# Two-head parts in the last two half-steps of attention, and statistics of x at other places in the conditioning

**Trace summary.** How to read it: one execution, slowest core, us unless ns; L and a number is a source line. 1 busy time by engine, 2 the same in 40 slices (tenths; PEclk the granted TensorE clock), 3 DMA queues, 4 the chain that set the end, 5 groups by cost and what they waited for, 6 DMA issues and landing times. The chain is left out here.

```text
span 913.3 us, 16961 instructions; the slowest of 8 cores (900.4 to 913.3 us)
## 1 busy us (share of the span) xinstructions
PE 687.1 (75%) x5329; PEld 352.6 (39%) x5329; DVE 660.8 (72%) x1374; ACT 538.5 (59%) x685; POOL 257.0 (28%) x246
## 2 busy tenths in 40 slices
PE   1226773345779999999975878899999998386776
PEld 0113432213545433333342566543333335154464
DVE  3568948777776999999327467699999944787532
ACT  4877871146744598777853623457777785254422
POOL 1113226446634004000003923400720000544433
PEclk9657696567979999999997997999999999677897
DMA  8995000040033101000003003210100000301000
GB/s 247 335 308 173 38 1 1 1 147 4 1 121 95 36 2 37 2 2 2 2 2 149 1 14 135 79 36 1 37 2 2 2 2 2 149 1 41 1 1 13
DMA packets 18614, 50.80 MB, mean 56 GB/s; under 512 B 3920, under 2 KB 10973, under 8 KB 15966
## 3 DMA queue, kind: packets, MB, share of 16 engines
q1 hardware_dynamic: 18520, 49.70, 16.5%
q10 hardware_dynamic: 8, 0.00, 0.0%
HBM read 45.16 MB, written 4.47 MB: 54 GB/s over the span
## 5 line engine op out<-in xcount | busy, mean ns | idle before, releaser
L2914 ACT ACTIVATE arena<-ps 128x1024 f32<-128x1024 f32 x256 | 247.9, 1022 | 74.0 <-PE ps L2768 73.2
L2862 DVE TENSOR_REDUCE arena<-ps 128x1 f32<-128x512 f32 x448 | 275.8, 682 | 9.5 <-PE ps L2738 7.3
L2784 PE MATMUL ps<-arena 128*32 128x256 f32 x2048 | 158.6, 390 | 3.3 <-issue 1.2
L2738 PE MATMUL ps<-arena 48*128 48x512 bf16 x480 | 150.4, 380 | 1.1 <-DVE arena L2859 0.8
L2768 PE MATMUL ps<-arena 49*128 49x512 bf16 x512 | 114.7, 381 | 4.8 <-ACT arena L2914 4.7
L2738 PEld LDWEIGHTS ps<-arena 48*128 48x128 bf16 x480 | 40.7, 93 | 122.6 <-issue 118.2
L2067 POOL TENSOR_TENSOR arena<-arena,neghalf 128x4 f32<-128x4 f32 (+1 forms) x12 | 16.9, 1405 | 238.5 <-DVE arena L2033 130.5
L163 ACT ACT_TABLE_LOAD x15 | 19.2, 1283 | 98.6 <-PEq L3000 22.4
L2201 PE MATMUL ps<-arena,w 128*128 128x512 bf16 (+1 forms) x244 | 62.2, 420 | 13.7 <-DVE arena L2193 13.5
L2784 PEld LDWEIGHTS ps<-arena 128*32 128x32 f32 x2048 | 43.4, 108 | 69.2 <-issue 63.8
L1455 PE MATMUL ps<-ident,arena 128*128 128x128 f32 x108 | 20.7, 352 | 49.1 <-DVE arena L1350 18.3
(11 more groups left out here) (392 smaller groups left out, 1217.0 us busy)
## 6 DMA issues: line engine op xcount, KB each, us to landing
arena<-in_ada_w SPq DMA_DIRECT2D x6, 1536.0 KB, 22.8
arena<-in_w SPq DMA_DIRECT2D x9, 1024.0 KB, 10.8
arena<-qk SPq DMA_DIRECT2D x72, 64.0 KB, 2.3
qk<-arena SPq DMA_DIRECT2D x16, 256.0 KB, 2.2
arena<-in_cond_w SPq DMA_DIRECT2D x1, 3584.0 KB, 14.0
arena<-in_w SPq DMA_DIRECT2D x3, 768.0 KB, 7.1
arena<-in_ada_w SPq DMA_DIRECT2D x1, 1792.0 KB, 10.4
arena<-in_w SPq DMA_DIRECT2D x7, 256.0 KB, 18.8
```

What stands on the lines that cost most here:

```text
L2738: return nc.tensor.matmul(m.ps[:, bank:bank + BANK], q_st[rows, s, j // 2, q * P:(q + 1) * P], k_st[rows, s, j // 2, half * BANK:(half + 1 ...
L2784: mm = nc.tensor.matmul(m.ps[32 * j:32 * j + 32, PV_BANK + cols.start:PV_BANK + cols.stop], v_st[:, h // 2 % 2, t, j, :], prob[:, step % S ...
L2862: nc.vector.tensor_reduce(maxes[:, h % 2, col, half:half + 1], m.ps[:, bank:bank + BANK], AX.X, ALU.max).then_inc(maxed.sem, 1)
L2914: nc.scalar.activation(prob[:, step % SLOTS, 2 * r:2 * r + 2, :].rearrange("p j n -> p (j n)"), m.ps[:, (2 + 2 * r) * BANK:(4 + 2 * r) * B ...
```

**Timings so far.**

- time, median of 3 runs: 912.53 us
- the profiled execution's own time: 914.83 us
- span of its slowest core: 913.3 us (all cores 900.4 to 913.3)
- busy: TensorE, VectorE, ScalarE: 687.1, 660.8, 538.5 us
- exp over 128x1024 (L2914), both layers: 256 instructions, 247.9 us
- reductions of row scores (L2862), both layers: 448 instructions, 275.8 us
- first and last exp of layer 1 start at: 304.3 and 464.2 us

**Computes.**

```
def _bitlinear(x, w, nw, b=None):
    xn = x * rsqrt(mean(x**2, -1, keepdims=True) + 1e-8) * nw
    xq, wq = _act_quant(xn), _weight_quant(w)     # wq = clip(round(w * s), -1, 1) / s, s = 1 / mean(|w|)
    return xq @ wq.T if b is None else xq @ wq.T + b

cc = silu(c)
h = _bitlinear(cc, wa0, na0)
h = _hgrn_mlp(h, wa1, na1, wa2, na2)
h = _bitlinear(h, wa3, na3, ba3)
h = _rmsnorm(h, wr, 1e-6)
params = _bitlinear(h, wa4, na4, ba4)             # 1536 x 1536
mx = _layernorm(x) * (1 + sc_msa) + s_msa         # needs the mean and variance of each row of x
...
attn = softmax(einsum('blhd,bmhd->bhlm', q, k) * HD ** -0.5, axis=-1)      # 16 heads, HD = 16, 1024 keys
out = einsum('bhlm,bmhd->blhd', attn, v) @ Wproj + bproj
```

**Change tried.** The last two halves (6 and 7) are split in two parts of four steps. A part does two of the four heads, and a step of it takes two key tiles: exp instructions, key scores and value products keep their number and shape. Each part has its own maxima, with a transpose, a read and stores of their own, and its own output, read from PSUM at its end. The outputs of two parts, each with two partial sums, are combined in the turning product, by a matmul with a constant that adds two blocks of rows, in place of the transpose. From step 36 on the row scores are spread at 3.5 units a step in place of 4, and so end at step 54 in place of 52. In the conditioning, the sums over tiles 4 to 7 of x stand earlier and the statistics made from them stand after the first two shifts of the large weight; the sums over the gate weights stand behind the last shift.

```diff
+            x_sums(range(4, T))
             wa3_out()
             weighted_columns()
             wa4_moments()
             x_sums(range(2, 4))
             wa4_ints()
-            x_sums(range(4, T))
-            x_statistics()
             dve.wait_ge(*wa4_in[pieces].upto(16))
...
             big_shift(0)
             big_shift(1)
+            x_statistics()
             side(above, 0.5, ALU.is_gt)
             big_shift(2)
             big_shift(3)
+            big_shift(4)
             gate_sums()
-            big_shift(4)
             side(below, -0.5, ALU.is_lt)
...
+SPLIT = 2
+LATE_STEP = TB * (NH - SPLIT - 1) - TB // 2
+LATE_UNITS = (7, 2)
+TURNS = [(h, 0) for h in range(NH - SPLIT)] + [(h, part) for h in range(NH - SPLIT, NH) for part in range(2)]
...
+    def work(step, r):
+
+        h, t = divmod(step, TB)
+        if split(h):
+            part, t = divmod(t, TB // 2)
+            return 2 * t + r, (2 * part, 2 * part + 1)
+        return t, (2 * r, 2 * r + 1)
...
+    def begins(step):
+        h, t = divmod(step, TB)
+        return t % (TB // 2 if split(h) else TB) == 0
...
     for step in fills:
-        upto = min(FIRST_UNITS + STEP_UNITS * (step + 1) + AHEAD_UNITS, units)
+        upto = FIRST_UNITS + STEP_UNITS * (min(step, LATE_STEP) + 1) + AHEAD_UNITS
+        upto = min(upto + max(0, step - LATE_STEP) * LATE_UNITS[0] // LATE_UNITS[1], units)
         if step == last_turn:
-            fills[step].append(("turn", NH - 1))
+            fills[step].append(("turn", len(TURNS) - 1))
         for u in range(done, upto):
             fills[step].append(("unit", u))
             h, n = divmod(u - FIRST_UNITS, UNITS)
             if u >= FIRST_UNITS and n + 1 == (TURN_BEHIND if h else 2):
-                fills[step].append(("turn", h))
+                fills[step].append(("turn", last_turn_of(h)))
+            if u >= FIRST_UNITS and split(h + 1) and n + 1 == UNITS // 2 + TURN_BEHIND:
+                fills[step].append(("turn", turn_of(h + 1)))
...
             def key_scores(step, r):
...
-                for j in (2 * r, 2 * r + 1):
-                    bank = (2 + j) * BANK
+                tile, heads = work(step, r)
+                for j in heads:
+                    bank = (2 + 2 * r + j % 2) * BANK
                     rows = slice(HALF_ROWS * (j % 2), HALF_ROWS * (j % 2) + SHIFT + 1)
-                    mm = nc.tensor.matmul(m.ps[:, bank:bank + BANK], k_st[rows, s, r, t * P:(t + 1) * P],
-                                          q_st[rows, s, r, q * HALF:(q + 1) * HALF], start=True, stop=True)
+                    mm = nc.tensor.matmul(m.ps[:, bank:bank + BANK], k_st[rows, s, j // 2, tile * P:(tile + 1) * P],
+                                          q_st[rows, s, j // 2, q * HALF:(q + 1) * HALF], start=True, stop=True)
...
             def turn_outputs(h, bank):
-                pe.wait_ge(*ot_ready.upto(h + 1))
+                pe.wait_ge(*ot_ready.upto(last_turn_of(h) + 1))
...
                 for t in range(TQ):
                     at = bank + t * P
+                    if split(h):
+                        for part in range(2):
+                            mm = nc.tensor.matmul(m.ps[:, at + part * P // 2:at + (part + 1) * P // 2],
+                                                  raw_outputs(h, part)[:, t * P:(t + 1) * P], fold, start=True, stop=True)
+                        continue
                     mm = nc.tensor.transpose(m.ps[:, at:at + P], o_t[:, h % 2, t * P:(t + 1) * P], m.ident[:, :])
...
-                if step % TB == 0 and step:
-                    read_outputs(step // TB - 1)
+                if begins(step) and step:
+                    read_outputs((step - 1) // TB, part_at(step - 1))
```

More of the change, by code:

```diff
@@ L2561, in attention @@
     row_in = S(*(f"row_in{i}" for i in range(2)))
+    row_first, = S("row_first")
     st_mm, exped, pv_mm, ot_ready, o_turned, normed, v_copied, ones_set = S(
@@ L2589, in attention, with split, turn_of, last_turn_of @@
     units = FIRST_UNITS + (NH - 1) * UNITS
+    def split(h):
+        return h >= NH - SPLIT
+    def turn_of(h, part=0):
+        return TURNS.index((h, part))
+    def last_turn_of(h):
+        return turn_of(h, 1 if split(h) else 0)
+    def work(step, r):
[4 more added lines that the diff above has]
+        return t, (2 * r, 2 * r + 1)
+    def part_at(step):
+        h, t = divmod(step, TB)
+        return t // (TB // 2) if split(h) else 0
+    def begins(step):
+        h, t = divmod(step, TB)
+        return t % (TB // 2 if split(h) else TB) == 0
+    fold = above[:, FIRST_PAIRS - 1, 1, 0:P // 2]
+    second_max_t = above[:, FIRST_PAIRS - 2, 0, 0:P].bitcast(BF16).rearrange("p (q n) -> p q n", q=2)
+    def turned_maxima(h, part):
+        return (second_max_t if part else max_t)[0:HG * TQ // 2 if split(h) else HG * TQ, h % 2, :]
+    def raw_outputs(h, part):
+        return above[:, 2 * (h - NH + SPLIT) + part, 0, :] if split(h) else o_t[:, h % 2, :]
     def first_col(pair, odd):
@@ L2632, in rows_of @@
     def rows_of(h):
-        return 16 * (HG * (h // 2) + 2 if h % 2 == 0 else HG * (h // 2 + 1))
+        return 16 * sum(HG // 2 if n == 0 or split(n) else HG for n in range(h % 2, h + 1, 2))
     def loaded(s, n):
@@ L2659, in load_maxima @@
                 s, q = h // 2 % STACKS, h % 2
[L2661 to L2666, removed]
+                for part in range(2 if split(h) else 1):
+                    sp.wait_ge(*max_read.upto(turn_of(h, part) + 1))
+                    if h == 0:
+                        first_shifts(sp, 0)
+                        return
+                    heads = (2 * part, 2 * part + 1) if split(h) else range(HG)
+                    for n, j in enumerate(heads):
+                        sp.dma_start(q_st[shift_row(j), s, j // 2, q * HALF:(q + 1) * HALF],
+                                     turned_maxima(h, part)[n * TQ:(n + 1) * TQ, :]).then_inc(
+                                         (row_first if split(h) and part == 0 else row_in[q]).sem, 16)
             stacks.load_first_queries(sp, 1)
@@ L2687, in _ @@
             pool.wait_ge(*ones_set.upto(2))
+            pool.wait_ge(*maxed.upto(FIRST_UNITS))
+            m.pool_chain.mark(pool.tensor_tensor(fold, m.ident[:, 0:P // 2], m.ident[:, P // 2:P], ALU.add))
             for i in range(NG):
@@ L2723, in fill @@
                         return
-                    nc.tensor.transpose(m.ps[0:HG * TQ, bank:bank + P], neg[:, x[1] % 2, :], m.ident[:, :]).then_inc(max_turned.sem, 1)
+                    h, part = TURNS[x[1]]
+                    rows = HG * TQ // 2 if split(h) else HG * TQ
+                    nc.tensor.transpose(m.ps[0:rows, bank:bank + P], neg[:, h % 2, part * rows:(part + 1) * rows],
+                                        m.ident[:, :]).then_inc(max_turned.sem, 1)
                     return
@@ L2759, in key_scores @@
                 s, q = h // 2 % STACKS, h % 2
-                if t == 0 and r == 0:
-                    pe.wait_ge(*row_in[q].upto(rows_of(h)))
+                if begins(step) and r == 0:
+                    if split(h) and part_at(step) == 0:
+                        pe.wait_ge(*row_first.upto(16 * HG // 2 * (h - NH + SPLIT + 1)))
+                    else:
+                        pe.wait_ge(*row_in[q].upto(rows_of(h)))
                 if step:
                     pe.wait_ge(*exped.upto(2 * (step - 1) + r + 1))
-                for j in (2 * r, 2 * r + 1):
-                    bank = (2 + j) * BANK
+                tile, heads = work(step, r)
+                for j in heads:
+                    bank = (2 + 2 * r + j % 2) * BANK
                     rows = slice(HALF_ROWS * (j % 2), HALF_ROWS * (j % 2) + SHIFT + 1)
-                    mm = nc.tensor.matmul(m.ps[:, bank:bank + BANK], k_st[rows, s, r, t * P:(t + 1) * P],
-                                          q_st[rows, s, r, q * HALF:(q + 1) * HALF], start=True, stop=True)
+                    mm = nc.tensor.matmul(m.ps[:, bank:bank + BANK], k_st[rows, s, j // 2, tile * P:(tile + 1) * P],
+                                          q_st[rows, s, j // 2, q * HALF:(q + 1) * HALF], start=True, stop=True)
                 mm.then_inc(st_mm.sem, 1)
@@ L2775, in values @@
                 if r == 0:
-                    if t == 0:
-                        if h % 2 == 0:
+                    if begins(step):
+                        if t == 0 and h % 2 == 0:
                             pe.wait_ge(*v_copied.upto(h // 2 + 1))
                         if h:
-                            pe.wait_ge(*ot_ready.upto(h))
+                            pe.wait_ge(*ot_ready.upto(turn_of(h, part_at(step))))
                     pe.wait_ge(*exped.upto(2 * step + 2))
                 cols = slice(r * HALF // 2, (r + 1) * HALF // 2)
-                for j in range(HG):
-                    mm = nc.tensor.matmul(m.ps[32 * j:32 * j + 32, PV_BANK + cols.start:PV_BANK + cols.stop], v_st[:, h // 2 % 2, t, j, :],
```

(68 more changed lines are left out.)

**Estimate beforehand.** It took TensorE and VectorE as nearly full while row scores run, and ScalarE as setting the last eleven steps; 912.5 - 2.6 (attention, two layers) - 1.3 (conditioning) = 908.6 us, range 905.0 to 911.8.

**After the run.** Slower: a run takes 0.78% more time than it did.

The kernel got slower: 921.88 us (median of 9 runs, 916.67 to 923.21) against 913.51 us for the kernel before, in runs taken side by side. The ratio is 1.0078 with a 95% interval of 1.0059 to 1.0098, about 7 us. The ratios and the means over the cores leave out slower executions, such as the one of 941.27 us among the nine of the kernel before, and the medians hold them. The profiled execution spans 920.9 us on its slowest core, which is core 0 here; the page of before followed core 7.

A forecast was written before the change was run, and what follows sets the result against it.

The forecast's parts named there:

- The turning of the outputs by folding products: Layer's end: eight folding products for four transposes, within 1.2 us a layer of cost that also covers output reads and turns.
- Spreading the row scores over two more steps: Attention steps with row scores: half a unit moved from each of about 15 steps; gain 0.8 to 4.3 us a layer, 2.5 taken.
- price of a step with 3.5 units: Attention, row-score steps: about 2.30 to 2.35 us, read between two-unit (2.21 us) and four-unit (2.43 us) steps.
- Splitting the halves: Attention: two more output reads of 0.60 us, one exposed at step 60, and extra turns, within the 1.2 us a layer.
- Moving the statistics of x out of the way in the conditioning: Conditioning: first sign waits 1.36 us for the shift, behind 1.40 us of sums over x; moving them saves 1.3 us.
- The strongest case on the other side: Attention: TensorE the true bound, spreading buys 0.8 us a layer, extras cost 2 us a layer; with the conditioning 913.6 us.

**Why the prediction was wrong.**

Forecast were 908.6 us, a gain of 4; measured were 921.88 us, against 913.51 us for the kernel before side by side. The main cause is the folding products, fp32 matmuls that took the place of transposes when the outputs of the last two halves are turned. A layer's attention has 64 steps; on the last nine (eleven before the change) no row scores are computed, and ScalarE's exp sets the pace.

- **The turning of the outputs by folding products: this term was mis-sized, and it is the main cause.** The prediction put eight folding products for four transposes into an estimate of 1.2 us a layer together with extra reads and turns, and named them at the layer's end only. All that this estimate covers came to 3.4 to 3.7 us a layer, of which the folding products are 2.5 to 2.6. Measured, the eight fp32 matmuls take 1.91 to 2.00 us against 0.60 to 0.66 for the transposes. That is 1.31 us at the layer's end, and another 1.2 to 1.3 us at step 58, where ScalarE waits for the key scores behind them (0.89 us in place of 0.29 on core 0). Over two layers it is 5.1 us. With the folding products replaced by transposes and everything else of the change kept, the kernel took 912.97 us, even with the kernel before (ratio 0.9993, and 907.3 against 906.9 us on the mean over the cores); with nothing but such products added to the kernel before it took 920.80 us (ratio 1.0083).
- **Spreading the row scores over two more steps was to save 2.5 us a layer.** The prediction had the right price of a step with 3.5 units, 2.30 to 2.35 us read between a two-unit and a four-unit step: steps 43 to 45 took 2.26, 2.42 and 2.30 us on core 0, though with the steps that turn maxima or outputs steps 36 to 47 took 2.52 us on average, and 2.61 us before. By that price it had worked out 0.8 us a layer. It then moved to 2.5 us for the chance that VectorE alone is the bound. VectorE was relieved (17.93 us busy of 20 for 19.09) and TensorE stayed full (19.93 for 19.61), so its work only moved. With four units a step put back, steps 36 to 55 took 0.7 and 0.6 us more in the two layers: that is the whole gain.
- **Splitting the halves was held cheap, with one exposed output read of 0.60 us.** About right: 0.8 and 0.5 us in steps 36 to 55, where maxima of the parts are turned and outputs read, and 0.4 and 0.2 us in steps 60 to 63 for the read at step 60. Together that is 1.2 and 0.7 us in the two layers, at least all that the spreading gives.
- **Moving the statistics of x out of the way in the conditioning was to save 1.3 us.** Right in mechanism and near in size: the first instruction that turns the shifted weight into signs follows ScalarE's own work, with a wait of 0.20 us in place of 1.36 on the core that the prediction read, and the stage ends 0.9 us earlier on average over nine traces. How much of that reaches the end is not shown: the first exp of layer 1 starts 0.2 us earlier in the kernel after than in the kernel before, and kernels with the same conditioning differ there by up to 2.8 us. In the time it can't be told from scatter (923.44 us without it, 921.88 us with it; 914.6 and 913.9 us on the mean over the cores).
- **The loss beyond the lengths was not foreseen.** The longer attention steps of the two layers (1.67 and 1.79 us) and their ends explain 1.67 + 1.79 + 2 x 1.31 = 6.1 us of the 8.7 us between the two profiled executions (mean of the cores). Most of the rest lies between the two layers, 3.56 - 1.31 = 2.2 us, where TensorE ran 34.6 us at 1.2 GHz instead of 29.0. But with such products added to the kernel before at the layer's end alone, that stretch was 2.1 us longer than in the kernel before, with 29.0 us at 1.2 GHz as there. "TensorE: Matmul & The Clock Gate" of the Trainium skill, in its part on the clock gate, says that the number of matmuls at the low clock when a kernel starts varies from run to run of the same kernel. The clock varies here too: the eight cores of one execution of the kernel before had 27.3 to 34.1 us at 1.2 GHz in that stretch, and the mean granted clock of one core went from 0.870 to 0.912 over nine executions of the kernel after. How much of the 2.2 us the change causes stays open.
- **The strongest case on the other side** came nearest, 913.6 us: TensorE as the true bound, the spreading worth 0.8 us, the extra work on the full engines. It named the right direction, yet put all the extra at 2 us a layer where it came to 3.4 to 3.7 us, and the costly part stood where TensorE feeds ScalarE and not among the full steps.

**What to carry to other kernels.**

An exact transpose and an fp32 matmul of the same data are not the same price: count the weight loads, and whether the trace records one or two per product, before a narrow fp32 matmul takes a transpose's place. The last steps of a stage, where one engine sets the pace, are a bad place for longer work on the engine that feeds it. And where two engines are both over 95% busy, price a relieved step from two measured steps of the trace and keep that price; a relief for one of the two is worth little.

**What had not been expected of the hardware.**

- An fp32 matmul of 64 columns against a 128 x 128 fp32 operand is recorded as two loads (186 to 192 ns each) and two matmuls; a transpose through the identity as one load (137 to 144 ns) and one matmul of 272 to 328 ns. In both the records start 0.11 us apart. Eight of the first take 2.00 us, four of the second 0.66 us. "FP8 and Floating Point Precision" of the Trainium skill, in its notes on TensorE's precision, has four passes for true fp32. The traces here record two loads and two matmuls for each product; how four passes would stand in them no run shows.
- The slowest of eight cores doesn't add up. Work of 2.6 and 2.7 us (lengths in the trace) moved the time by ratios of 1.0008 and 1.0012 alone and 1.0083 together, while the mean over the cores rose by 3.3, 4.3 and 8.7 us. The three rises of the mean nearly add up (3.3 + 4.3 = 7.6), so with effects of this size the mean over the cores is the better witness.
- 1.2 us more of idle TensorE at the end of each layer's attention cost as much as 1.3 us more of matmuls there: 3.7 and 3.3 us for two layers on the mean of the cores.
